# One softmax for the expert choice and the next step's attention, and the attention sums ahead of the placing

## The diff under test

The logits of step s (32 values a partition) and the attention scores of step s+1 (16 values, padded to 32 with -1e30) are put into one tile, `both`. One maximum, one subtraction, one exponential, one sum and one reciprocal serve both softmaxes. The two operations of `att_scores` now stand ahead of `logits`. The shares, the product and the sums of the attention of s+1 now stand ahead of `place(s)`, which was ahead of them; `place` loses its sum and its reciprocal. The instruction that negates the probabilities takes them from `both_inv`. Ahead of the loop, a softmax over the attention of step 0 alone runs the same way.

```diff
@@ -681,11 +679,13 @@
             rstd = sb2("rstdb", [T, J])
             near = sb2("near", [T, J])
             lg = sb2("lg", [T, J, E])
-            lmax = sb2("lmax", [T, J])
+            both = sb2("both", [T, 2 * J, E])
+            both_max = sb2("both_max", [T, 2 * J])
+            below = sb2("below", [T, 2 * J, E])
+            powers = sb2("powers", [T, 2 * J, E])
+            both_sum = sb2("both_sum", [T, 2 * J])
+            both_inv = sb2("both_inv", [T, 2 * J])
             eqm = sb2("eqm", [T, J, E])
-            lex = sb2("lex", [T, J, E])
-            lexp = sb2("lexp", [T, J, E])
-            lsum = sb2("lsum", [T, J])
             wmax = sb2("wmax", [T, J])
             oh = sb2("oh", [T, J, E], BF16)
             oh_sum = sb2("oh_sum", [T, E], BF16)
...
@@ -757,7 +756,7 @@
             s_perm_set = sem_in(ph, "s_perm_set")
             x_in, gat, x_out = [s_x_in0, s_x_in1], [s_gat0, s_gat1], [s_x_out0, s_x_out1]
             idx_in = [s_idx0, s_idx1]
-            NATT, NPR, NLG, NROUTE, NPLACE, NAWAY = 7, 3, 3, 10, 4, 9
+            NATT, NPR, NLG, NROUTE, NPLACE, NAWAY, NBOTH = 3, 3, 3, 7, 3, 9, 4
 
             def over_steps(eng, step):
 
...
@@ -871,7 +870,7 @@
                     act.activation(at_block[:, j, 0, :], away[:, j, T3:T3 + NB], ACT.Relu,
                                    bias=tok_all[:, bass.ds(s * J + j, 1)], scale=ntok_all[:, bass.ds(s * J + j, 1)])\
                        .then_inc(s_at_ready, 1)
-                    act.activation(at_block[:, j, 1, :], away[:, j, T3:T3 + NB], ACT.Relu, bias=prb[:, j:j + 1],
+                    act.activation(at_block[:, j, 1, :], away[:, j, T3:T3 + NB], ACT.Relu, bias=both_inv[:, j:j + 1],
                                    scale=nprb[:, j:j + 1]).then_inc(s_at_ready, 1)
 
                 q_copy(0)
...
@@ -890,10 +889,6 @@
                                    xl_all[:, bass.ds(s, 1), :, :].rearrange("p a j e -> p (a j) e"), ACT.Copy)\
                        .then_inc(s_xl, 1)
 
-                def att_exp(s):
-                    act.wait_ge(s_att, NATT * s + 4)
-                    act.activation(att2[:, :, :], att2[:, :, :], ACT.Exp).then_inc(s_att_exp, 1)
-
                 def root(s):
                     act.wait_ge(s_aggr2, J * (s + 1))
                     act.wait_ge(s_rstd2, 3 * s)
...
@@ -901,9 +896,10 @@
                     act.wait_ge(s_ln, s + 1)
                     act.activation(std[:, :], std[:, :], ACT.Exp, scale=-0.5).then_inc(s_std2, 1)
 
-                def logit_exp(s):
-                    act.wait_ge(s_route, NROUTE * s + 2)
-                    act.activation(lexp[:, :, :], lex[:, :, :], ACT.Exp).then_inc(s_l_exp, 1)
+                def both_exp(u):
+                    act.wait_ge(s_both, NBOTH * u + 2)
+                    act.wait_ge(s_att, NATT * u)
+                    act.activation(powers[:, :, :], below[:, :, :], ACT.Exp).then_inc(s_l_exp, 1)
 
                 def one_hots(s):
 
...
@@ -911,7 +907,8 @@
                     act.wait_ge(s_place, NPLACE * (s + 1))
                     act.wait_ge(s_perm_mm, s)
                     act.wait_ge(s_at_ready, 3 * J * s)
-                    act.activation(nprb[:, :], prb[:, :], ACT.Copy, scale=-1.0).then_inc(s_away, 1)
+                    act.wait_ge(s_both, NBOTH * (s + 2))
+                    act.activation(nprb[:, :], both_inv[:, 0:J], ACT.Copy, scale=-1.0).then_inc(s_away, 1)
                     passed(act, s_act_passed)
                     for j in range(J):
                         act.activation(away[:, j, 0:T3], upto[:, 0:T3], ACT.Abs, bias=row[:, j:j + 1], scale=-1.0)\
...
@@ -943,9 +940,7 @@
                         hots(s - 1, J - 1)
                     if ahead > 1:
                         inverse_t(s + 2)
-                    logit_exp(s)
-                    if ahead > 0:
-                        att_exp(s + 1)
+                    both_exp(s + 1)
                     if ahead > 3:
                         q_copy(s + 4)
                     if ahead > 1:
...
@@ -957,7 +952,7 @@
 
                 xl_of(0, 0)
                 xl_of(1, 1)
-                att_exp(0)
+                both_exp(0)
                 q_copy(2)
                 inverse_t(1)
                 q_copy(3)
...
@@ -967,6 +962,8 @@
             def _(dve):
                 nc.vector.memset(heads[:, :], 0.0)
                 nc.vector.memset(seen[:, :], 0.0)
+                nc.vector.memset(both[:, 0:J, :], 0.0)
+                nc.vector.memset(both[:, J:2 * J, H:E], -1e30)
                 nc.vector.memset(ksum[:, :, :], 0.0).then_inc(s_dve_setup, 1)
                 dve.wait_ge(s_dve_setup, 1)
                 for b in range(P // QD):
...
@@ -1002,24 +999,35 @@
                     nc.vector.tensor_tensor(att[:, :, :], gl[:, par, :, :], gx[:, par, :, H * HW:TW], ALU.add)\
                       .then_inc(s_att, 1)
                     dve.wait_ge(s_att, NATT * s + 1)
-                    nc.vector.scalar_tensor_tensor(att2[:, :, :], att[:, :, :], 0.01, att[:, :, :], ALU.mult, ALU.max)\
+                    nc.vector.scalar_tensor_tensor(both[:, J:2 * J, 0:H], att[:, :, :], 0.01, att[:, :, :],
+                                                   ALU.mult, ALU.max).then_inc(s_att, 1)
+
+                def both_less(u):
+
+                    nc.vector.tensor_reduce(both_max[:, :], both[:, :, :], axis=AX.X, op=ALU.max).then_inc(s_both, 1)
+                    dve.wait_ge(s_both, NBOTH * u + 1)
+                    dve.wait_ge(s_l_exp, u)
+                    nc.vector.tensor_tensor(below[:, :, :], both[:, :, :], wide(both_max[:, :], E), ALU.subtract)\
+                      .then_inc(s_both, 1)
+
+                def both_shares(u):
+
+                    dve.wait_ge(s_l_exp, u + 1)
+                    nc.vector.tensor_reduce(both_sum[:, :], powers[:, :, :], axis=AX.X, op=ALU.add).then_inc(s_both, 1)
+                    dve.wait_ge(s_both, NBOTH * u + 3)
+                    if not (isinstance(u, int) and u < 2):
+                        dve.wait_ge(s_at_ready, 3 * J * (u - 1))
+                    nc.vector.reciprocal(both_inv[:, :], both_sum[:, :]).then_inc(s_both, 1)
+
+                def att_shares(s):
+
+                    dve.wait_ge(s_both, NBOTH * (s + 1))
+                    nc.vector.tensor_tensor(att2[:, :, :], powers[:, J:2 * J, 0:H], wide(both_inv[:, J:2 * J], H), ALU.mult)\
                       .then_inc(s_att, 1)
-                    dve.wait_ge(s_att, NATT * s + 2)
-                    nc.vector.tensor_reduce(atm[:, :], att2[:, :, :], axis=AX.X, op=ALU.max).then_inc(s_att, 1)
-                    dve.wait_ge(s_att, NATT * s + 3)
-                    nc.vector.tensor_tensor(att2[:, :, :], att2[:, :, :], wide(atm[:, :], H), ALU.subtract)\
-                      .then_inc(s_att, 1)
 
                 def att_sum(s, par):
 
-                    dve.wait_ge(s_att_exp, s + 1)
-                    nc.vector.tensor_reduce(atm[:, :], att2[:, :, :], axis=AX.X, op=ALU.add).then_inc(s_att, 1)
-                    dve.wait_ge(s_att, NATT * s + 5)
-                    nc.vector.reciprocal(ati[:, :], atm[:, :]).then_inc(s_att, 1)
-                    dve.wait_ge(s_att, NATT * s + 6)
-                    nc.vector.tensor_tensor(att2[:, :, :], att2[:, :, :], wide(ati[:, :], H), ALU.mult)\
-                      .then_inc(s_att, 1)
-                    dve.wait_ge(s_att, NATT * s + 7)
+                    dve.wait_ge(s_att, NATT * (s + 1))
                     nc.vector.tensor_tensor(pr[:, :, :, :],
                                             gx[:, par, :, 0:H * HW].rearrange("p j (h w) -> p j h w", h=H),
                                             wide(att2[:, :, :], HW), ALU.mult).then_inc(s_pr, 1)
...
@@ -1063,22 +1071,22 @@
                     nc.vector.scalar_tensor_tensor(lg[:, :, :], lg[:, :, :], -0.5, wide(rstd[:, :], E),
                                                    ALU.mult, ALU.mult).then_inc(s_lg, 1)
                     dve.wait_ge(s_lg, NLG * s + 2)
-                    nc.vector.tensor_tensor(lg[:, :, :], lg[:, :, :], gate_bc[:, :].rearrange("p (a e) -> p a e", a=1)
+                    nc.vector.tensor_tensor(both[:, 0:J, :], lg[:, :, :], gate_bc[:, :].rearrange("p (a e) -> p a e", a=1)
                                             .broadcast_to([T, J, E]), ALU.add).then_inc(s_lg, 1)
 
-                def choose(s):
+                def choose(s, ahead):
                     dve.wait_ge(s_lg, NLG * (s + 1))
-                    nc.vector.tensor_reduce(lmax[:, :], lg[:, :, :], axis=AX.X, op=ALU.max).then_inc(s_route, 1)
+                    if ahead > 0:
+                        dve.wait_ge(s_att, NATT * (s + 1) + 2)
+                    both_less(s + 1)
+                    dve.wait_ge(s_both, NBOTH * (s + 1) + 2)
+                    nc.vector.scalar_tensor_tensor(eqm[:, :, :], below[:, 0:J, :], 0.0, desc[:, :, :], ALU.is_equal, ALU.mult)\
+                      .then_inc(s_route, 1)
                     dve.wait_ge(s_route, NROUTE * s + 1)
```

(45 more changed lines are left out.)

## The program it belongs to

```python
alpha = softmax(leaky_relu(alpha_l + alpha_r, 0.01), axis=1)      # 4 heads
tmp = einsum('nh,nhd->nd', alpha[:n], xt[col[:n]])                # graph part
x = x + graph_part + linear_attention                             # then layer norm -> h
probs = softmax(h @ gate_w + gate_b)                              # 8 experts
idx, prb = argmax(probs), max(probs)
pos = (cumsum(one_hot(idx)) * one_hot(idx)).sum(-1) - 1           # slot in the expert
# the experts' two products follow, for the kept tokens
```

## The kernel as it stood

| what | value |
|---|---|
| time, median of 3 | 1533.71 us (1529.23 to 1534.67) |
| profiled execution's own time | 1530.32 us |
| its span | 1528.5 us |
| PE busy | 1415.3 us (93%) |
| DVE busy | 1125.5 us (74%) |
| ACT busy | 904.9 us (59%) |
| POOL busy | 685.7 us (45%) |

### One profiled run, no edit

The page is one execution under the profiler, slowest core; times in us unless marked ns, Lnnn a source line. Parts: engine busy times, 40 slices in busy tenths (PEclk is TensorE's granted clock), DMA queues, the critical chain, the costliest instruction groups (busy, mean ns, idle before and its releaser), DMA issues. The chain is left out here.

```text
span 1528.5 us, 30469 instructions
## 1 busy us (share of the span) xinstructions
PE 1415.3 (93%) x9008; PEld 1263.2 (83%) x9008; DVE 1125.5 (74%) x2869; ACT 904.9 (59%) x2045; POOL 685.7 (45%) x604
## 2 busy tenths in 40 slices
PE   6999999998888788879689999999999999999995
PEld 6999999997766666767469999999999999999995
DVE  6888888884678677778746777777776776867765
ACT  3554555552556555656556767667676676767663
POOL 1100000004765666667253555546546446446434
PEclk9999999997788878898779999999999999999998
DMA  4334333322454445454421111213113131122000
GB/s 100 75 85 87 87 78 82 86 62 72 102 123 102 109 93 114 99 120 114 136 59 56 36 50 47 70 40 102 40 41 92 39 98 41 39 73 50 10 15 19
DMA packets 131134, 112.46 MB, mean 74 GB/s; under 512 B 69068, under 2 KB 116877, under 8 KB 130936
## 3 DMA queue, kind: packets, MB, share of 16 engines
q1 hardware_dynamic: 78196, 72.83, 18.7%
q0 software_dynamic: 52864, 38.82, 11.8%
HBM read 76.17 MB, written 43.85 MB: 79 GB/s over the span
## 5 line engine op out<-in xcount | busy, mean ns | idle before, releaser
L1694 DVE TENSOR_TENSOR h_lo<-q_all,h_hi 128x496 fp32r<-128x496 f32 x256 | 173.2, 676 | 197.2 <-PE psY L1777 86.8
L1473 POOL DMA_INDIRECT out<-q_all,to_i x124 | 171.8, 1385 | 308.9 <-issue 283.9
L1561 ACT ACTIVATE h_hi<-psH,b_sb 128x496 fp32r<-128x496 f32 x256 | 172.7, 674 | 231.5 <-PE psH L1800 222.8
L1777 PE MATMUL psY<-w_hi,h_hi 128*124 128x256 f32 x1024 | 289.2, 282 | 0.0
L1777 PE MATMUL psY<-w_hi,h_lo 128*124 128x256 f32 x1024 | 287.1, 280 | 0.0
L1777 PE MATMUL psY<-w_lo,h_hi 128*124 128x256 f32 x1024 | 286.8, 280 | 0.0
L1777 PEld LDWEIGHTS psY<-w_lo,h_hi 128*124 128x124 f32 x1024 | 188.9, 184 | 8.9
L1777 PEld LDWEIGHTS psY<-w_hi,h_hi 128*124 128x124 f32 x1024 | 188.8, 184 | 8.0
L1456 POOL DMA_INDIRECT q_all<-out,from_i x112 | 166.8, 1489 | 54.8 <-issue 54.8
L1777 PEld LDWEIGHTS psY<-w_hi,h_lo 128*124 128x124 f32 x1024 | 189.1, 185 | 0.0
L1563 ACT ACTIVATE q_all<-psH,b_sb 128x496 f32<-128x496 f32 x256 | 170.9, 667 | 0.0
(11 more groups left out here) (255 smaller groups left out, 3221.3 us busy)
## 6 DMA issues: line engine op xcount, KB each, us to landing
x_sb<-in_x SPq DMA_DIRECT2D x50, 448.0 KB
q_all<-in_L_ffn_w SPq DMA_DIRECT2D x16, 1024.0 KB
graph_table<-tab_sb SPq DMA_DIRECT2D x25, 511.0 KB
out<-xd SPq DMA_DIRECT2D x25, 448.0 KB
x_sb<-in_x SPq DMA_DIRECT2D x50, 52.0 KB
out<-q_all,to_i POOLq DMA_INDIRECT x128
q_all<-out,from_i POOLq DMA_INDIRECT x112
graph_table<-tab_sb SPq DMA_DIRECT2D x25, 59.3 KB
```

The costliest lines, as they stand in the source:

```text
L1473: pool.indirect_dma_start(out=out, in_=o_sb[:, par, j, :], in_offset=None, out_offset=bass.IndirectOffsetOnAxis(ap=to_i[:, par, j:j + 1], ...
L1561: act.activation(h_hi[:, f % 4, :], psH[f % 2][:, 0:TS3], ACT.Relu, bias=b1_sb[:, bass.ds(e * NF + f, 1)]).then_inc(s_hhi_ready, 1)
L1694: nc.vector.tensor_tensor(h_lo[:, f % 4, :], hf[:, f % 4, :], h_hi[:, f % 4, :].bitcast(F32), ALU.subtract).then_inc(s_hlo_ready, 1)
L1777: ins = nc.tensor.matmul(psY[par][j // 2][0:T3, (j % 2) * D:(j % 2 + 1) * D], hh[:, f % 4, j * T3:(j + 1) * T3], w[:, f, :], start=f == 0 ...
```

## On the chip

Slower: a run takes 0.53% more time than it did.

The changed kernel takes 1542.52 us (median of 19 runs, 1535.26 to 1545.21), beside 1533.17 us for the kernel before (19 runs). The ratio is 1.0053, with a 95% interval of 1.0039 to 1.0068: about 8 us slower by the ratio, 9.4 us by the medians. The profiled execution took 1537.05 us, less than all but one of the 19; its span is 1535.2 us, 6.7 us above the span before. Busy times hardly moved: DVE 1125.5 to 1122.3 us, ACT 904.9 to 900.0 us.

A forecast was written before the change was run, and what follows sets the result against it. The prediction took a ring of ScalarE, TensorE and VectorE to bound the middle stage. Saved operations counted nothing, steps without the remote wait about zero, and nine loop iterations 21 us of delay, giving 1555 us, range 1537 to 1566.

The forecast's parts named there:

- the side: Whole kernel against the kernel before: slower, chance 0.82; within half a per cent 0.12; faster 0.06.
- The later one-hots: ScalarE, each step: nprb, first of the one-hots, starts 5.4 us after inv_t instead of 2.5, which is 2.9 later.
- The saved operations count as nothing: About four small VectorE operations and one exponential saved a step lie under the mix, so they gain nothing.
- The remote wait counts from the loop's end: ScalarE before inv_t, every second step: wait starts behind one_hots, so inv_t comes later; nine iterations give 13 to 26 us.
- the idle time before the root: ScalarE, steps with the remote wait: may absorb its part, leaving about half of the 2.9 us delay.
- The strongest way to the other side: Remote wait ends before one_hots, hiding the delay; xd comes 0.26 us nearer in 25 steps, about 1527 us; faster: chance 0.06.

## Review

### Why the prediction was right on the side and wrong on the size

**The main cause.** Placing the tokens behind the attention sums starts ScalarE's one-hots about 3 us later in every step, and the root (the inverse square root of the rows' variances, which VectorE needs for the logits) starts behind them. In the loop this cost little, because ScalarE had idle time to give up there, ahead of the root and ahead of `inv_t`, its copy of what TensorE has transposed. In the last three steps it shows. The changed kernel is level with the kernel before at `xd` of step 22, VectorE's first operation on a finished mix (720.20 and 720.38 us), and from there to the end it takes 6.9 us more. Of these, 4.4 us are the three roots, which VectorE gets later after xd, and 2.8 us a collision told below. The order alone, put into the kernel before, made it 6.5 us slower (ratio 1.0042, 1.0016 to 1.0067); the whole change has a ratio of 1.0053 (1.0039 to 1.0068).

**The later one-hots: right.** The prediction had nprb, the first of them, start 2.9 us later, 5.4 us after inv_t. It starts 5.44 us after it (521.16 to 526.60 us).

**The saved operations count as nothing: right as far as the intervals show.** VectorE's busy time fell by 3.2 us, and no gain came of it. With the merged softmax alone the full kernel took 1.0017 (0.9989 to 1.0045) of the kernel before, no gain. Without the row gathers the merge alone even cost 10.8 us; TensorE's wait for the choice grew there from 4.2 to 12.7 us in 220 us of the traces.

**The remote wait counts from the loop's end: wrong, and this is the failed step.** In every second step ScalarE idles ahead of inv_t, in the profile for a cause named remote. The prediction let the delay of the one-hots go through this wait in nine loop iterations, for 13 to 26 us, and 21 in the sum. The gap of 8.1 us between the one-hots and the next inv_t was read as a delay that starts there; only 5.3 us of it are idle time, ahead of which ScalarE waits for the root and takes it and finishes the last one-hots. The traces show the wait giving way: when the one-hots ended 3 us later, the gap shrank to 5.0 us, and the steps that end with this wait kept their mean, 16.3 us before and 16.4 us after. About half of the delay went into the idle time before the root, as the prediction had allowed: 25.5 us in 18 steps before the change, none after. The wait is tied to the row gathers: without them the remote waits are gone and the kernel before takes 1480.61 us. Then the delay does appear, with 1507.57 us for the changed kernel, 27.0 more, and 1.04 us a step in the loop. So the loss that was forecast for the loop was mostly hidden by a wait that ends for another reason. An estimate of what the loop did lose is the cost by the ratio, 6.0 to 10.4 us, less the 6.9 us behind xd of step 22 in the traces: between 1 us gained and 4 us lost.

**The side was in part luck.** The time lies in the stated range of 1537 to 1566 us and on the forecast side, but most of the loss stands in the last three steps, which the prediction did not price, and not in the loop.

**The strongest way to the other side: right in its mechanism, wrong in its time.** The prediction had said that if the remote wait ends at a time set before the one-hots, the delay vanishes in it, and the kernel gets faster, to 1527 us. The delay did vanish, or nearly, in the loop. The last steps were left out there: in step 22 inv_t has no idle time before it, and the last two steps have no inv_t, so nothing behind the root gives the delay back. In step 23 the root starts 5.65 us after xd, and 3.40 us before the change.

**Missed: a collision at the end.** The placing of step 22 moved into GpSimd's memset, and a VectorE instruction of 0.17 us took 3.00 us. With the memset made to wait for that placing the instruction took 0.17 us again, and the kernel 1.0015 (0.9997 to 1.0033) of the kernel before. The Trainium skill, SBUF — State Buffer, in the section Who interferes with whom, has a tensor_scalar in a 2-port mode and a GpSimd instruction share a port pair that one of them holds for the whole instruction, and the other fully blocks. The trace agrees in its times: the held instruction ends at 735.45 us, the memset at 735.43. In which mode the instruction ran no run here shows.

### What to carry to other kernels

A gap between the end of one engine's work and its next start is no fixed delay: see in a second step, or in a kernel with that work moved, whether the gap or its end stays put, before multiplying a shift by the number of iterations. Then price the steps that lack the wait by themselves, here the unrolled last ones, because a delay that the loop absorbs can be paid there. When VectorE work is moved, look at what GpSimd is doing at its new time.

### What the runs showed of the hardware

Here a record of TensorE ended well before its result could be used. In the kernel before, the timeline of 520 to 551 us has this transposition, whose copy by ScalarE began only at 534.77 us, 3.6 us after the record's end, with nothing else in the way that the profile shows; GpSimd was issuing row gathers meanwhile:

```profile
530.94 0.27 PE L1183 MATMUL psD<-ident,inv_den 125*32 125x125 f32 x1
...
533.04 1.21 POOL L830 DMA_INDIRECT gx<-graph_table,idx  x1 [0.31 <-issue]
534.56 1.22 POOL L830 DMA_INDIRECT gx<-graph_table,idx  x1 [0.30 <-issue]
```

The trace's semaphore events have the transposition's signal at 534.67 us, so the work, or its signal, was late, not ScalarE. Leaving the gathers out of the kernel before removed the remote waits, 46.4 us in 280 us of its trace, and 52.1 us of its time. Whether the data they move or GpSimd's issuing of them holds TensorE up was not tried and stays open. The Trainium skill says in the same section of SBUF — State Buffer that TensorE and ScalarE never wait on anyone at their SBUF ports. These runs tie TensorE's late signal to the gathers, but do not show that a port is the place.
